# Windowed attention layers on eight cores: one copy of both mixing halves, a new order of work on every engine, and 20 first fillers

### Which function is being tuned?

```python
def local_attention(q, k, v):          # windows of 32 tokens, each sees itself and the one before
    ...
    sim = jnp.einsum('bhwie,bhwje->bhwij', bq, bk2) * QK_SCALE
    sim = jnp.where(mask, -jnp.finfo(sim.dtype).max, sim)
    attn = jax.nn.softmax(sim, -1)
    out = jnp.einsum('bhwij,bhwje->bhwie', attn, bv2)
    return out.reshape(b, h, n, d)

def attn_layer(x, Wqkv, qs, ksc, Wo):  # 16 heads of 64
    ...                                # q, k: l2norm, scale, rotary
    out = local_attention(q, k, v)
    out = out.transpose(0, 2, 1, 3).reshape(b, n, INNER)
    return out @ Wo

def ffn_layer(x, g, bln, W1, b1, W2, b2):
    ...                                # layer norm to xn
    hg = xn @ W1 + b1
    a, gate = jnp.split(hg, 2, -1)
    return a * jax.nn.gelu(gate, approximate=False) @ W2 + b2

for i in range(DEPTH):                 # DEPTH = 6
    x = attn_layer(shift_tokens(x), ...) + x
    x = ffn_layer(shift_tokens(x), ...) + x
```

### What does the change do?

Both halves of the mixing product now stay in the two banks, in other columns: a half writes every second group of 32 columns of 256 in each bank. The second half waits for the first on TensorE alone, and ScalarE copies all four windows with two instructions of 64 partitions and 256 elements, where it had four of 128 elements. `heads` has the chunk as its outer index. Every engine's list of stages is in a new order, partly with new leads. The kernel's first fillers are 20, not 14.

```diff
-START_FILL = 14
+START_FILL = 20
...
-        heads = sb("heads", [P, PAIRS, SLOTS])
+        heads = sb("heads", [P, CHUNKS, PAIRS, CHUNK])
...
                     if n:
-                        pe.wait_ge(heads_kept[1], n)
+                        pe.wait_ge(heads_kept, n)
                     keep_clock(B_MIX, 2 if n < FILLED else 1)
                 else:
-                    pe.wait_ge(heads_kept[0], n + 1)
+                    pe.wait_ge(half_mixed, n + 1)
...
-                                last = pe.matmul(PS[:, B_MIX + g, j * 2 * WIN:(j + 1) * 2 * WIN],
+                                out_of = PS[:, B_MIX + g, 0:8 * WIN].rearrange("p (h j a q) -> p h j a q", h=2, j=2, a=2)
+                                last = pe.matmul(out_of[:, :, j, half, :],
...
-            def keep_heads(n, half):
+            def keep_heads(n):
                 l, s, qd = place(n)
-                act.wait_ge(mixed[half], n + 1)
+                act.wait_ge(mixed, n + 1)
...
                 for h in range(2):
                     f = slice(h * HD, (h + 1) * HD)
-                    src = PS[f, B_MIX:B_MIX + 2, 0:4 * WIN].rearrange("p g (j h q) -> p g j h q", j=2, h=2)[:, :, :, h, :]
-                    at = s * CHUNK + 2 * half * WIN
-                    dst = heads[f, 2 * qd:2 * qd + 2, at:at + 2 * WIN].rearrange("p j (g q) -> p g j q", g=2)
-
-                    g = 0 if s + half else 1
-                    last = act.activation(dst[:, g:], src[:, g:], ACT.Copy)
-                last.then_inc(heads_kept[half], 1)
+                    src = PS[f, B_MIX:B_MIX + 2, 0:8 * WIN].rearrange("p g (h c q) -> p c g h q", h=2, q=WIN)[:, :, :, h, :]
+                    dst = heads[f, s, 2 * qd:2 * qd + 2, :].rearrange("p j (a g q) -> p (j a) g q", a=2, g=2)
+                    last = act.activation(dst, src, ACT.Copy)
+                last.then_inc(heads_kept, 1)
```

More of the change, by code:

```diff
@@ L263, in build @@
         v_moved = [sem(f"v_moved_{i}") for i in range(V_RING)]
-        mixed = [sem("mixed_01"), sem("mixed_23")]; heads_kept = [sem("heads_kept_01"), sem("heads_kept_23")]
+        half_mixed = sem("half_mixed"); mixed = sem("mixed"); heads_kept = sem("heads_kept")
         f_wo = sem("f_wo"); f_res = sem("f_res"); f_cent = sem("f_cent"); f_sq = sem("f_sq"); f_var = sem("f_var")
@@ L647, in mix @@
                                 k = slice(WIN * w, WIN * (w + 1))
-                                last = pe.matmul(PS[:, B_MIX + g, j * 2 * WIN:(j + 1) * 2 * WIN],
+                                out_of = PS[:, B_MIX + g, 0:8 * WIN].rearrange("p (h j a q) -> p h j a q", h=2, j=2, a=2)
+                                last = pe.matmul(out_of[:, :, j, half, :],
                                                  v[side][k, j * P:(j + 1) * P, a], p[k, j, side, b],
                                                  start=(side == 0 and i == 0), stop=(side == 1 and i == 2))
-                last.then_inc(mixed[half], 1)
+                last.then_inc((half_mixed, mixed)[half], 1)
             def out_project(m, qd):
                 l, s = m // CHUNKS, m % CHUNKS
-                for kept in heads_kept:
-                    pe.wait_ge(kept, m * QUADS + qd + 1)
+                pe.wait_ge(heads_kept, m * QUADS + qd + 1)
                 if qd == 0:
@@ L667, in out_project @@
                 for hp in (2 * qd, 2 * qd + 1):
-                    last = pe.matmul(PS[:, bank_f(m), columns(s, F_MIX)], wo[:, l % 2, hp, :], heads[:, hp, rest(s)],
+                    last = pe.matmul(PS[:, bank_f(m), columns(s, F_MIX)], wo[:, l % 2, hp, :], heads[:, s, hp, columns(s)],
                                      start=(hp == 0), stop=(hp == PAIRS - 1))
@@ L717, in _ @@
             for step in STEPS:
-                norm_a(step + TICK_0)
+                fill(step)
+                chunk(step, 1, out_project, 0)
+                chunk(step, 4, up, 1, f_xn, f_gates)
                 unit(step, 2, project, 0)
-                chunk(step, 4, up, 1, f_xn, f_gates)
+                chunk(step, 2, out_project, 2)
+                chunk(step, 2, out_project, 3)
                 fill(step)
-                unit(step, -3, mix, 1)
-                at_last(step, 2, z_variance, 0)
-                chunk(step, 1, out_project, 0)
+                unit(step, 1, sum_squares)
                 fill(step)
                 unit(step, 0, scores)
[L727 to L730, removed]
+                unit(step, 3, project, 1)
                 early(step, 4, up, 0, f_gate, f_up)
                 chunk(step, 1, out_project, 1)
+                norm_a(step + TICK_0)
                 chunk(step, 2, ln_centre)
                 unit(step, -2, mix, 0)
-                unit(step, 2, sum_squares)
+                unit(step, 1, values)
                 fill(step)
-                unit(step, 3, project, 1)
+                unit(step, -2, mix, 1)
+                early(step, 4, down)
+                at_last(step, 2, z_variance, 0)
+                unit(step, 1, spread_norms)
+                at_last(step, 1, z_centre, 0)
                 chunk(step, 2, ln_var)
-                chunk(step, 1, out_project, 2)
-                early(step, 4, down)
-                at_last(step, 1, z_centre, 0)
             keep_clock(B_NORM, 3)
@@ L866, in copy_values @@
                 if n >= V_RING:
-                    act.wait_ge(mixed[1], n - V_RING + 1)
+                    act.wait_ge(mixed, n - V_RING + 1)
                 act.activation(v_own[:, n % V_RING, :], PS[:, B_PROJ, 0:COLS], ACT.Copy).then_inc(v_raw, 1)
-            def keep_heads(n, half):
+            def keep_heads(n):
                 l, s, qd = place(n)
-                act.wait_ge(mixed[half], n + 1)
+                act.wait_ge(mixed, n + 1)
                 if l:
@@ L936, in _ @@
                 norm_a(step + TICK_0)
-                chunk(step, 3, ln_rstd)
-                chunk(step, 5, next_tokens)
-                unit(step, -3, keep_heads, 1)
-                at_last(step, 2, z_rstds, 0)
[L941 to L947, removed]
+                early(step, 3, table, GELU)
+                next_rotary(step, 4)
+                unit(step, 1, copy_values)
+                unit(step, -2, keep_heads)
+                chunk(step, 2, ln_log)
+                chunk(step, 2, ln_rstd)
+                at_last(step, 1, z_square, 0)
+                at_last(step, 2, z_rstds, 0)
+                chunk(step, 4, next_tokens)
+                early(step, 3, gates)
+                unit(step, 3, squared, 0)
+                unit(step, 0, exponents)
                 unit(step, 2, log_norms)
-                unit(step, 3, squared, 0)
+                chunk(step, 1, ln_square)
                 unit(step, 2, norms)
-                at_last(step, 1, z_square, 0)
-                early(step, 3, table, GELU)
-                early(step, 3, gates)
+                unit(step, 4, squared, 1)
                 early(step, 3, table, LN_EXP)
@@ L1136, in turn @@
                 if n >= R3:
-                    dve.wait_ge(mixed[1], n - R3 + 1)
+                    dve.wait_ge(mixed, n - R3 + 1)
                 dve.transpose(pT[:, n % R3, :].bitcast(U32), pn[:, n % R2, :].bitcast(U32)).then_inc(turned, 1)
@@ L1181, in _ @@
             for step in STEPS:
-                norm_a(step + TICK_0)
[L1183 to L1188, removed]
+                unit(step, 2, cosines, 0)
+                early(step, 4, hidden)
+                at_last(step, 0, z_add, 0)
+                chunk(step, 3, ln_shift)
+                unit(step, 1, sines, 0)
+                unit(step, 0, find_peaks)
+                unit(step, -1, invert_sums)
+                unit(step, 1, lower_norms)
+                unit(step, -1, divide)
+                norm_a(step + TICK_0)
                 unit(step, 0, shift)
-                unit(step, -1, divide)
                 early(step, 4, next_x)
                 unit(step, 3, swap, 1)
+                unit(step, 1, normalise_keys)
                 unit(step, -1, lower_probs)
[L1194 to L1197, removed]
                 unit(step, 3, cosines, 1)
                 chunk(step, 1, residual)
-                unit(step, 2, normalise_keys)
                 unit(step, 3, sines, 1)
-                unit(step, 3, sines, 0)
-                at_last(step, 0, z_add, 0)
+                unit(step, -1, turn)
+                chunk(step, 2, ln_scale)
+                unit(step, 2, floor_squares)
+                unit(step, 3, swap, 0)
                 at_last(step, 3, z_scale, 0)
@@ L1276, in _ @@
             for step in STEPS:
+                unit(step, 0, lower_values)
+                chunk(step, 5, next_tokens)
+                unit(step, 2, lower_squares, 0)
                 first_norm(step + TICK_0, 6, lower_x)
-                unit(step, 3, lower_squares, 1)
-                chunk(step, 4, next_tokens)
-                unit(step, 3, lower_squares, 0)
+                unit(step, 2, lower_squares, 1)
+                unit(step, 1, add, 0)
```

(4 more changed lines are left out.)

### What does the profiler show before the change?

One profiled execution on the slowest core, in us unless ns is written; L12 is line 12 of the kernel. 1 busy time (PEld: TensorE's weight loads), 2 busy tenths in 40 slices (PEclk: granted clock), 3 DMA queues, 4 the chain that ended last, 5 costly groups with the idle time before them and its releaser, 6 DMA issues.

```text
span 470.2 us, 23415 instructions; the slowest of 8 cores (461.9 to 470.2 us)
## 1 busy us (share of the span) xinstructions
PE 423.5 (90%) x8870; PEld 322.5 (69%) x8870; DVE 394.8 (84%) x1418; ACT 376.5 (80%) x1476; POOL 287.7 (61%) x438
## 2 busy tenths in 40 slices
PE   7988999999999979889898988898988989898986
PEld 3775567687777757767676766777776767676654
DVE  5775898988899957899998999998999998999823
ACT  3573577979798947989989898989899998989755
POOL 1355887764677744487775768775878755665200
PEclk9787888888888857999999999999999999999999
DMA  7700222231121210222231212401222310000100
GB/s 184 227 3 1 57 60 68 59 115 40 52 66 58 79 68 20 59 59 59 59 123 42 59 58 61 135 29 43 60 59 75 116 31 26 26 27 24 28 2 19
DMA packets 22863, 28.61 MB, mean 61 GB/s; under 512 B 4192, under 2 KB 20960, under 8 KB 22752
## 3 DMA queue, kind: packets, MB, share of 16 engines
q1 hardware_dynamic: 22464, 26.77, 19.3%
q10 hardware_dynamic: 288, 0.33, 0.2%
HBM read 18.24 MB, written 0.20 MB: 39 GB/s over the span
## 4 chain that ended last, share of the span: by engine, by line
PE 60%; ACT 22%; issue 10%; DVE 7%; POOL 0%; ACTq 0%; DVEq 0%
PE PS L648 10%; PE PS L668 9%; PE PS L417 8%; ACT L912 8%; PE PS L554 6%; PE PS L567 6%; PE PS L597 4%; ACT heads L885 4%; PE PS L699 2%; PE PS L582 2%; PE PS L620 2%; ACT pe L860 2%; ACT sq L835 2%; ACT gate L908 2%; PE PS L584 1%
## 5 line engine op out<-in xcount | busy, mean ns | idle before, releaser
L1239 POOL TENSOR_TENSOR rsum<-rt 128x256 f32<-128x256 f32 (+1 forms) x144 | 100.4, 717 | 65.2 <-DVE rt L1075 42.7
L1227 POOL TENSOR_TENSOR sq_lo<-sq 128x256 bf16<-128x256 f32 (+1 forms) x144 | 91.0, 640 | 56.9 <-ACT sq L835 56.2
L860 ACT ACTIVATE pe<-sh,rn 128x64 f32<-128x64 f32 x288 | 96.7, 336 | 1.8
L885 ACT ACTIVATE heads<-PS 64x128 f32<-64x128 f32 (+1 forms) x288 | 75.3, 262 | 19.3 <-PE PS L648 15.3
L554 PE MATMUL PS<-xs,w_qkv 128*128 128x128 bf16 (+1 forms) x864 | 70.2, 222 | 0.0
L835 ACT ACTIVATE sq<-PS 128x256 f32<-128x256 f32 (+1 forms) x144 | 52.9, 368 | 21.0 <-PE PS L554 18.8
L417 PE MATMUL PS<-filler 128*128 128x512 bf16 x164 | 60.8, 424 | 7.4 <-ACT heads L885 5.9
L648 PEld LDWEIGHTS PS<-pT,v_before 32*128 32x128 bf16 x1584 | 43.9, 94 | 33.7 <-issue 24.6
L648 PE MATMUL PS<-pT,v_before 32*128 32x64 bf16 x1584 | 65.4, 192 | 0.7 <-ACT heads L885 0.6
L648 PE MATMUL PS<-pT,v_own 32*128 32x64 bf16 x1584 | 64.0, 191 | 0.0
L1064 DVE STREAM_SHUFFLE partner<-PS 128x256 f32<-128x256 f32 (+1 forms) x144 | 60.8, 422 | 0.0
(11 more groups left out here) (125 smaller groups left out, 940.6 us busy)
## 6 DMA issues: line engine op xcount, KB each, us to landing
w_qkv<-in_w_qkv SPq DMA_DIRECT2D x48, 192.0 KB, 2.9
v_before<-v_own SPq DMA_DIRECT2D x72, 96.0 KB, 2.0
wo<-in_wo SPq DMA_DIRECT2D x6, 512.0 KB, 4.7
w<-in_w SPq DMA_DIRECT2D x6, 384.0 KB, 4.8
v_before<-v_own SPq DMA_DIRECT2D x48, 32.0 KB, 1.9
w<-in_w SPq DMA_DIRECT2D x6, 192.0 KB, 5.7
rot<-in_rot SPq DMA_DIRECT2D x1, 768.0 KB, 6.4
wq_a_sb<-in_wq_a ACTq DMA_DIRECT2D x1, 256.0 KB, 3.6
```

Source lines behind the costliest of these rows:

```text
L860: last = act.activation(pe_[:, n % R3, cols], sh[:, n % R3, cols], ACT.Exp, scale=rn[:, n % R4, 2 * j + h:2 * j + h + 1], accum_out=total[ ...
L885: last = act.activation(dst[:, g:], src[:, g:], ACT.Copy)
L1227: pool.tensor_tensor(pairs_of(sq_lo[:, n % R3, c, :])[:, :, u:], pairs_of(words)[:, :, u:], pairs_of(part(words, HIGH))[:, :, u:], ALU.sub ...
L1239: pool.tensor_tensor(pairs_of(rsum[:, n % R4, c, :])[:, :, u:], turned_by(0), turned_by(1), ALU.add).then_inc(rotsum[c], 1)
```

### How long did it take before?

| what | value |
|---|---|
| time, median of 3 runs | 471.37 us (468.68 to 474.31) |
| profiled execution, its own time | 472.13 us |
| profiled execution, span of its slowest core | 470.2 us (all cores: 461.9 to 470.2) |
| TensorE busy | 423.5 us (90%) |
| VectorE busy | 394.8 us (84%) |
| ScalarE busy | 376.5 us (80%) |
| GpSimd busy | 287.7 us (61%) |
| mean granted TensorE clock of that core | 0.916 |

### What was predicted before the run?

No engine alone at its limit: hand-offs bound it from 180 us (VectorE's floor 5.05 us per unit), slow-clock matmuls before. 471.4 - 11 (hand-offs) - 2 (slow-clock stretch) + 2 (fillers) = 460 us, range 446 to 474.

### Faster or slower?

The edit cost 16.5% of the run time.

| what | before | after |
|---|---|---|
| time, median | 470.02 us (467.26 to 474.31, 4 runs) | 545.15 us (543.28 to 546.55, 4 runs) |
| ratio to before | | 1.1647, 95% interval 1.1579 to 1.1714 |
| span of the profiled execution, slowest core | 470.2 us | 543.6 us |
| TensorE busy | 423.5 us | 465.9 us |
| VectorE busy | 394.8 us | 407.1 us |

A forecast was written before the change was run, and what follows sets the result against it.

The forecast's parts named there:

- That takes 0.28 us of 4.88 from ScalarE: ScalarE's copies of the mixed heads: two for four, 766 ns for 1044, saving 0.28 us of 4.88 per unit.
- The rival named: Longer chain at chunk ends waits in several engines' fixed orders: 18 chunks lose 1.5 us each, about 485 us; slower 0.16.
- 11 us: Gain over 48 units from fewer hand-off waits, a little over half of the 18 us at most to win.
- VectorE loses no work: VectorE's work per unit stays, so its 5.05 us per unit is the floor and 0.37 us the most to win.
- the loop in which the second mixing half waits for the copy of the first: In the mixing, TensorE waits 3.9 us in 200 us for the first mixing copy; the change was to remove this loop.
- The six fillers: At the kernel's start, six more first fillers at 0.38 us add at most 2.3 us, 2 us counted.

### Why was the prediction wrong?

- **The main cause: 48 table loads that no line asks for, ahead of the norms.** The forecast was 460 us, from two fewer copies and a better order; the kernel took 545.15 us. The new list of ScalarE loads GELU's table at the start of a step and brings back the table of logarithms and exponentials only at its end, but the exponentials, logarithms and norms stand between the two. Each of the three got a load of 1.283 us, 3 for each of 16 chunks, 61.6 us in all. With that one load moved to right behind the gates, and everything else of the change in place, the kernel took 469.02 us: 76 us back. With only that load moved to behind the norms of the next step in the kernel before, in the old orders and with four copies, the time rose from 472.61 to 577.06 us.
- **The step that failed** was "That takes 0.28 us of 4.88 from ScalarE" as the whole account of ScalarE: the copies were priced, and the new order of its list was read for waits but not for which table each function would find. The page of before had the price, 32 loads of 1283 ns, and the diff showed the exponentials, logarithms and norms now standing between the two loads. ScalarE's busy time rose from 376.5 to 424.8 us where it was forecast to fall by about 20 us. The Trainium skill, page "ScalarE: Activation LUTs", section "Table sets: the hidden batching unit", says that a pass of the compiler puts a load before every activation that needs one; the loads at the exponentials, logarithms and norms agree with it. The same section has exponential and logarithm together in one set; here the norms' exponential got a load of its own right behind the logarithm's (at 259.60 us, the logarithm's at 258.08 us), so the load that was put in ahead of the logarithm did not serve both.
- **The rival named was not the one that came.** It was a longer chain at each chunk's end, about 485 us. With the tables in place that chain costs no net time: 469.02 us with the new orders against 472.61 us.
- **Why a load costs more than its own 1.283 us.** Norms are what VectorE splits, TensorE spreads and VectorE multiplies into the keys that the next scores need. From 240 to 440 us VectorE waited 22.0 us for them, up to 2.9 us at a time. Then the clock falls. TensorE of the kernel after, in stretches of 2 us (busy, matmuls, granted clock):

```profile
308.00:310.00 2.00, 2.00 (x45) 1.00 0.46 125
310.00:312.00 2.00, 0.47 (x5) 1.00 0.10 35
312.00:314.00 2.00, 0.50 (x9) 1.00 0.00 0
314.00:316.00 2.00, 1.71 (x14) 0.50 0.00 0
316.00:318.00 2.00, 2.00 (x51) 0.50 0.20 57
318.00:320.00 2.00, 2.00 (x18) 0.50 0.37 108
...
324.00:326.00 2.00, 2.00 (x51) 0.50 0.36 107
326.00:328.00 2.00, 2.00 (x32) 0.59 0.01 4
328.00:330.00 2.00, 2.00 (x54) 1.00 0.01 4
```

  TensorE is nearly idle from 310 to 314 us, waiting for the norms (2.4 us up to 312.9 us) and then for the next x (0.6 us). Then the granted clock is 0.50 (1.2 GHz) until some time between 326 and 328 us, and 1.00 (2.4 GHz) after. With the table in its place TensorE was idle at most 0.4 us in any such 2 us from 256 to 268 us, and the clock stayed at 1.00. Over the span TensorE's 8876 matmuls take 465.9 us against 426.5 us with the table in its place, so 39.4 of the 76.5 us between the spans are slower matmuls and 37.1 us are waiting. In the kernel before with the late table the slower matmuls are 89.5 of 106.5 us. In that kernel VectorE waited most for the sums of squares (62.6 us, against 26.6 before), so the loads seem to reach the loop by more than one stage there. These shares are read from traces; no run held the clock up while the loads stayed, so how much one would get back without the other is open.
- **Place, not amount.** Two kernels with 48 loads each in their steps took 470.55 us and 515.76 us; with the 32 written loads alone the time was 469.02 us. In the first, the 16 extra ones stand behind the norms; in the second, one more load per chunk stands ahead of them. The kernel after has 80 such loads, 48 of them extra, and took 545.15 us: 16 ill-placed loads cost about 45 us, and 48 cost 76, so the cost isn't proportional to the count. Why not is open.
- **The gain was also forecast too large.** Without the table fault the forecast would still have been 460 against 469.02 us: a ratio of 0.9925 (0.9883 to 0.9968), not 0.976. "That takes 0.28 us ... from ScalarE" was right in size (0.25 us per unit, 18.1 us in all) and brought nothing: the merged copy alone, in the old orders, gave a ratio of 1.000 (0.9955 to 1.0046). ScalarE waited 54.0 us instead of 18.8 for projections, and TensorE 9.4 us instead of 5.9 for the later copy ahead of the mixing. The "11 us" that the orders were to win is the term that was too large: with the table in its place and 14 fillers as before, copy and orders together gave 0.998 (0.9941 to 1.0019). The wait of VectorE for the sums of squares did go, 11.8 us from 240 to 440 us, but one of 10.9 us for ScalarE's squares came in its place. And "VectorE loses no work" missed that the same 1418 instructions took 404.0 us instead of 394.8. The next rows are VectorE's split of the norms and one rotary product, 240 to 440 us, first of the kernel before and then with the table behind the gates:

```profile
L1075 DVE TENSOR_TENSOR rt<-partner,rot 128x256 f32<-128x256 f32 x50 | 20.5, 448 | 0.0
...
L1093 DVE TENSOR_TENSOR rn_lo<-rn 128x4 bf16<-128x4 f32 x37 | 9.8, 266 | 0.0
```

```profile
L1071 DVE TENSOR_TENSOR rt<-partner,rot 128x256 f32<-128x256 f32 x49 | 23.5, 480 | 0.0
...
L1089 DVE TENSOR_TENSOR rn_lo<-rn 128x4 bf16<-128x4 f32 x36 | 17.1, 476 | 0.6 <-ACT rn L848 0.6
```

  A product of 4 columns takes 476 ns where it took 266. GpSimd's sums of the same stretch went from 710 to 806 ns, which fits two engines that now work side by side more often. On the slowest cores, over the whole span, GpSimd was at work during more than half of the time of 16 of the 104 such rotary products before and of 49 of 104 with the table behind the gates; those took 618 and 547 ns on average, the others 407 and 426. No run tested that as a cause.
- **A wait that was read wrongly.** The forecast counted on removing "the loop in which the second mixing half waits for the copy of the first" and took TensorE's 3.9 us of waiting at a filler for it. That filler stands ahead of the first half, where TensorE waits for the copies of the unit before, and the change keeps this wait. The second half waited 0.6 us in the whole span of the kernel before:

```profile
L648 PE MATMUL PS<-pT,v_before 32*128 32x64 bf16 x1584 | 65.4, 192 | 0.7 <-ACT heads L885 0.6
```

  The filler's wait for the copies is gone in the kernel with the table behind the gates, while with the merged copy alone it grew from 5.9 to 9.4 us over the span. So it is the new order that removed it.
- **The six fillers.** They were priced at up to 2.3 us. With 14 instead of 20, and the table in its place, the kernel took 470.93 us against 469.02, intervals overlapping: no cost shows. They do change the clock, which the forecast left out. Over ten executions of each, a core's mean granted clock was above 0.95 in 51 of 80 cases with 20 and in 8 of 80 with 14; another kernel with 20, the one with extra loads behind the norms, had 54 of 80. The slowest core mostly wasn't among them (below 0.95 in eight of ten executions with 20), so little of it reached the time.

### What carries over to other kernels?

When a list of ScalarE's work is put in a new order, write beside every stage the table that it needs and follow it through the list once: a load written too late doesn't fail, it only adds one at each function on the way. Price a stage's delay by who waits for it, since the same load made no difference that could be told behind the norms and cost more than its own length ahead of them. Time taken from an engine that waits for others in the same loop can be worth nothing, as the 0.25 us per unit were here: look first in the trace whether its instructions or its waits end the step.

### What did the runs show of the hardware that was not expected?

- A table load took 1283 ns wherever it stood, and the next function began 1.29 to 1.30 us after the load's start (255.34 to 256.63 us), right behind a squaring that ended at 255.31 us. The Trainium skill, page "ScalarE: Activation LUTs", section "What ACT_TABLE_LOAD costs", gives 1283 ns and a drain of about 1380 ns besides, 2.66 us for a switch. The 1283 ns agree; no drain of that length shows between those instructions, and the measurement decides.
- Of three equal table loads written in a row, the trace shows one (48 loads in the group, not 80).
- Some 3 us of idle time on TensorE in a stretch of 4 were followed by more than 12 us at half its clock, and 16 extra loads, 20.5 us in all, made the kernel about 45 us slower (ratio 1.089 against 0.9925, of 472 us).
- Six more fillers in the first 8 us of the kernel went with a mean granted clock above 0.95 in 51 of 80 cases (a core in an execution), against 8 of 80 with 14.
